# Layernorm statistics of a 32-batch attention and channel-mix kernel: two summing passes on ScalarE in place of VectorE's statistics

## The edit

The mean of each tile is the accumulated sum of x scaled by -1/256 in an ACT pass over 128x256; a second ACT pass accumulates (x - mean)^2. Both write their elementwise output into `rows`, which is overwritten later. VectorE turns the four sums into variance plus epsilon in one small operation in step 3. VectorE's statistics stay for batch 0 only.

```diff
--- before.py
+++ after.py
@@ -91,9 +91,9 @@
         19: [(("k", 1, 2), ("k", 0, 2))],
     }
     ACT_WORK = {
-        0: [("k", 0, 1)],
-        1: [("k", 1, 1)],
-        2: [("copy", 3, -1)],
+        0: [("k", 0, 1), ("mean", 0, 2), ("mean", 1, 2)],
+        1: [("k", 1, 1), ("mean", 2, 2), ("mean", 3, 2)],
+        2: [("copy", 3, -1), ("squares", 0, 2), ("squares", 1, 2), ("squares", 2, 2), ("squares", 3, 2)],
         3: [("v", 0, 1)],
         4: [("v", 1, 1), ("hi_r", 0, 1)],
         5: [("kf", 0, 1), ("hi_r", 1, 1)],
@@ -111,10 +111,10 @@
         19: [("q", 1, 2)],
     }
     DVE_WORK = {
-        0: [("k", 0, 1), ("stats", 0, 2)],
-        1: [("k", 1, 1), ("stats", 1, 2)],
-        2: [("stats", 2, 2), ("stats", 3, 2), ("moments", 0, 2), ("moments", 1, 2), ("moments", 2, 2), ("moments", 3, 2), ("ln", 0, 2)],
-        3: [("mix_r", 0, 1)],
+        0: [("k", 0, 1)],
+        1: [("k", 1, 1)],
+        2: [],
+        3: [("var", 0, 2), ("mix_r", 0, 1)],
         4: [("turned", 2, 0), ("mix_r", 1, 1)],
         5: [("recip", 0, -1)],
         8: [("spread", 0, -1)],
@@ -209,6 +209,7 @@
         stats = sb("stats", [P, TILES, 6], f32)
         mean_var = sb("mean_var", [P, TILES, 2], f32)
         neg_mean = sb("neg_mean", [P, TILES], f32)
+        squares = sb("squares", [P, TILES], f32)
         var_eps = sb("var_eps", [P, TILES], f32)
         rstd = sb("rstd", [P, TILES], f32)
         minus_half = sb("minus_half", [P, TILES], f32)
@@ -227,8 +228,9 @@
         v_cleared = [sem(f"v_cleared{p}") for p in range(2)]
         ones_in = [sem(f"ones_in{p}") for p in range(2)]
         x_loaded, x_used = [sem(f"x_loaded{p}") for p in range(2)], sem("x_used")
-        bn_ready, moments_ready, ln_scalars, rstd_ready, rows_ready = (
-            sem("bn_ready"), sem("moments_ready"), sem("ln_scalars"), sem("rstd_ready"), sem("rows_ready"))
+        bn_ready, moments_ready = sem("bn_ready"), sem("moments_ready")
+        mean_ready, squares_ready, var_ready, rstd_ready, rows_ready = (
+            sem("mean_ready"), sem("squares_ready"), sem("var_ready"), sem("rstd_ready"), sem("rows_ready"))
 
         filled = {(kind, m): sem(f"filled_{kind}{m}") for kind, m, _ in SLOTS}
         drained = {(kind, m): sem(f"drained_{kind}{m}") for kind, m, _ in SLOTS}
@@ -368,7 +370,7 @@
         def _(pool):
             def work(kind, m, p, parity):
                 if kind == "rstd":
-                    pool.wait_ge(ln_scalars, 2 * (p + 1))
+                    pool.wait_ge(var_ready, p + 1)
                     nc.gpsimd.tensor_tensor(rstd[:, :], var_eps[:, :], minus_half[:, :], ALU.pow).then_inc(rstd_ready, 1)
 
                     if has(p - 1):
@@ -493,6 +495,18 @@
                     if has(p - 1):
                         act.wait_ge(x_used, TILES * p)
                     nc.scalar.activation(gate[:, m, :], src[:, :], ACT.Tanh, scale=0.5).then_inc(drained[kind, m], 1)
+                if kind == "mean":
+
+                    act.wait_ge(x_loaded[parity], 16 * (p // 2 + 1))
+                    act.wait_ge(filled["xT", 1], p)
+                    act.wait_ge(rows_ready, TILES * p)
+                    nc.scalar.activation(rows[:, m, :], x_in[parity][:, m, :], ACT.Copy, scale=-1.0 / D,
+                                         accum_out=neg_mean[:, m:m + 1]).then_inc(mean_ready, 1)
+                if kind == "squares":
+                    act.wait_ge(mean_ready, TILES * p + m + 1)
+                    act.wait_ge(var_ready, p)
+                    nc.scalar.activation(rows[:, m, :], x_in[parity][:, m, :], ACT.Square, bias=neg_mean[:, m:m + 1],
+                                         accum_out=squares[:, m:m + 1]).then_inc(squares_ready, 1)
                 if kind == "xT":
 
                     wait(act, x_split, CH * p)
@@ -532,7 +546,7 @@
                     if has(b):
                         exps(b, j)
                     for kind, m, ahead in ACT_WORK.get(j, []):
-                        if has(b + ahead):
+                        if has(b + ahead) and not (kind in ("mean", "squares") and b == -2):
                             work(kind, m, b + ahead, (parity + ahead) % 2)
 
             for n, (name, w) in enumerate(weight.items()):
@@ -595,17 +609,10 @@
                         dve.wait_ge(max_drained[u], GS * (GROUPS * p + m + 1))
                     wait(dve, shift_in[m % 2], 64 * (2 * p + m // 2))
                     nc.vector.transpose(shifts[:, m % 2, :], maxes[:, m % 2, :]).then_inc(maxes_turned[m % 2], 1)
-                if kind == "stats":
-                    dve.wait_ge(x_loaded[parity], 16 * (p // 2 + 1))
-                    nc.vector.bn_stats(stats[:, m, :], x_in[parity][:, m, :]).then_inc(bn_ready, 1)
-                if kind == "moments":
-                    dve.wait_ge(bn_ready, TILES * p + m + 1)
-                    nc.vector.bn_aggr(mean_var[:, m, :], stats[:, m, :]).then_inc(moments_ready, 1)
-                if kind == "ln":
-                    wait(dve, rows_ready, TILES * p)
-                    dve.wait_ge(moments_ready, TILES * (p + 1))
-                    nc.vector.tensor_scalar(neg_mean[:, :], mean_var[:, :, 0], -1.0, None, ALU.mult).then_inc(ln_scalars, 1)
-                    nc.vector.tensor_scalar(var_eps[:, :], mean_var[:, :, 1], EPS, None, ALU.add).then_inc(ln_scalars, 1)
+                if kind == "var":
+                    dve.wait_ge(squares_ready, TILES * p)
+                    dve.wait_ge(rstd_ready, p)
+                    nc.vector.tensor_scalar(var_eps[:, :], squares[:, :], 1.0 / D, EPS, ALU.mult, ALU.add).then_inc(var_ready, 1)
 
             def maxima(b, j, parity):
                 kind, pair = STEPS[j]
@@ -628,7 +635,7 @@
                 for j in range(NS):
                     maxima(b, j, parity)
                     for kind, m, ahead in DVE_WORK.get(j, []):
-                        if has(b + ahead) and not (kind in ("stats", "moments", "ln") and b == -2):
+                        if has(b + ahead) and not (kind == "var" and b == -2):
                             work(kind, m, b + ahead, (parity + ahead) % 2)
                     if b == -1 and j == 3:
                         nc.vector.memset(q_stack[1][:, :, :].bitcast(f32), 0.0).then_inc(stacks_cleared[1], 1)
@@ -638,11 +645,16 @@
             nc.vector.memset(o_inv[:, :, :], 0.0).then_inc(o_inv_cleared, 1)
             nc.vector.memset(maxes[:, :, :], 0.0).then_inc(maxes_cleared, 1)
             nc.vector.memset(q_stack[0][:, :, :].bitcast(f32), 0.0).then_inc(stacks_cleared[0], 1)
+
+            dve.wait_ge(x_loaded[0], 16)
             for t in range(TILES):
-                work("stats", t, 0, 0)
+                nc.vector.bn_stats(stats[:, t, :], x_in[0][:, t, :]).then_inc(bn_ready, 1)
             for t in range(TILES):
-                work("moments", t, 0, 0)
-            work("ln", 0, 0, 0)
+                dve.wait_ge(bn_ready, t + 1)
+                nc.vector.bn_aggr(mean_var[:, t, :], stats[:, t, :]).then_inc(moments_ready, 1)
+            dve.wait_ge(moments_ready, TILES)
+            nc.vector.tensor_scalar(neg_mean[:, :], mean_var[:, :, 0], -1.0, None, ALU.mult).then_inc(mean_ready, TILES)
+            nc.vector.tensor_scalar(var_eps[:, :], mean_var[:, :, 1], EPS, None, ALU.add).then_inc(var_ready, 1)
             for n, (name, w) in enumerate(weight.items()):
                 if n == 2:
 
```

## What the kernel has to compute

```python
# x: (32, 512, 256) float32, 16 heads of 16
def _layernorm(x, axis=-1, eps=1e-05):
    m = jnp.mean(x, axis=axis, keepdims=True)
    v = jnp.var(x, axis=axis, keepdims=True)
    return (x - m) / jnp.sqrt(v + eps)

xn = _layernorm(x, axis=-1)
x = x + _L0_attn_ref(xn, q_proj, k_proj, v_proj, o_proj) + _L0_ffn_ref(xn, W_r, W_k, W_v, mu_r, mu_k)
# attn: causal softmax attention; ffn: sigmoid(W_r.xr) * W_v.(relu(W_k.xk)^2), with xr, xk mixed from xn and xn shifted by one token
```

## The kernel as it stood

| | |
|---|---|
| time, median of 3 runs (lowest to highest) | 1641.06 us (1640.82 to 1641.76) |
| the profiled execution: its own time; its span in the trace | 1644.05 us; 1642.3 us |
| mean granted clock of PE | 0.973 |
| busy: PE, DVE, ACT, POOL | 95%, 86%, 67%, 71% |
| DVE statistics (L600), aggregates (L603), two small scalings (L607, L608), over the span | 50.2, 11.6, 5.4, 5.2 us |
| ACT exponentials (L526), over the span | 655.5 us |
| one accumulator readout by DVE (L621) | 141 ns, 2048 times |

### Profiler output for the unedited kernel

One profiled execution on the slowest core, in us unless ns is written; L12 is line 12 of the kernel. 1 busy time (PEld: TensorE's weight loads), 2 busy tenths in 40 slices (PEclk: granted clock), 3 DMA queues, 4 the chain that ended last, 5 costly groups with the idle time before them and its releaser, 6 DMA issues. The chain is left out here.

```text
span 1642.3 us, 46736 instructions
## 1 busy us (share of the span) xinstructions
PE 1556.9 (95%) x16896; PEld 1139.9 (69%) x16896; DVE 1415.9 (86%) x5106; ACT 1103.3 (67%) x1480; POOL 1163.4 (71%) x1641
## 2 busy tenths in 40 slices
PE   4799999999999999999999999999999999999985
PEld 3667777777777777777777777777777777777634
DVE  6678999989999998999999899989989999998851
ACT  3267776777777777777777777776777777777641
POOL 5467777787777778777777877777787777778521
PEclk9799999999999999999999999999999999999966
DMA  4134454334445433444543344454334445433401
GB/s 135 28 87 105 113 119 102 82 90 103 110 113 119 104 78 91 105 108 113 119 106 82 86 106 106 113 119 103 82 88 105 108 113 119 106 82 73 106 16 34
DMA packets 92710, 159.09 MB, mean 97 GB/s; under 512 B 30016, under 2 KB 62912, under 8 KB 92480
## 3 DMA queue, kind: packets, MB, share of 16 engines
q1 hardware_dynamic: 92480, 156.10, 40.1%
HBM read 18.61 MB, written 16.78 MB: 22 GB/s over the span
## 5 line engine op out<-in xcount | busy, mean ns | idle before, releaser
L621 DVE CUSTOM_DVE_ANT_0 top<-top,causal 128x512 f32<-128x512 f32 (+3 forms) x2048 | 946.8, 519 | 150.8 <-PE top L713 141.2
L526 ACT ACTIVATE probs<-score 128x1024 f32<-128x1024 f32 x640 | 655.5, 1024 | 185.5 <-PE score L730 177.5
L426 POOL TENSOR_SCALAR_AFFINE_SELECT probs<-probs 128x256 f32<-128x256 f32 (+1 forms) x896 | 426.7, 490 | 337.1 <-ACT probs L526 335.9
L713 PE MATMUL top<-k_stack,q_stack 63*128 63x512 f32 (+3 forms) x2048 | 402.6, 350 | 26.2 <-DVE maxes L621 22.1
L713 PEld LDWEIGHTS top<-k_stack,q_stack 63*128 63x128 f32 x2048 | 238.1, 186 | 170.7 <-DVE maxes L621 100.2
L730 PE MATMUL score<-q_stack,k_stack 64*128 64x512 f32 (+3 forms) x2048 | 343.8, 334 | 5.1 <-ACT probs L526 5.1
L753 PE MATMUL attn<-probs,v_ones 128*17 128x512 f32 (+3 forms) x4096 | 333.1, 444 | 0.9 <-POOL probs L426 0.9
L621 DVE DVE_READ_ACCUMULATOR2_ANT maxes<- 128x1 f32 x2048 | 288.3, 141 | 0.0
L730 PEld LDWEIGHTS score<-q_stack,k_stack 64*128 64x128 f32 x2048 | 211.2, 189 | 15.7 <-ACT probs L526 6.7
L806 PEld LDWEIGHTS bank<-w_o,mix_k 64*128 64x128 f32 x1536 | 150.8, 193 | 41.7 <-issue 41.2
L806 PE MATMUL bank<-w_o,mix_k 64*128 64x256 f32 x1536 | 164.6, 289 | 13.1 <-POOL mix_k L392 12.9
(11 more groups left out here) (76 smaller groups left out, 2081.4 us busy)
## 6 DMA issues: line engine op xcount, KB each, us to landing
q_stack<-split_a SPq DMA_DIRECT2D x192, 256.0 KB, 4.5
k_stack<-split_b SPq DMA_DIRECT2D x192, 256.0 KB, 5.9
x_in<-x SPq DMA_DIRECT2D x32, 512.0 KB, 3.9
o_c<-o_cols SPq DMA_DIRECT2D x256, 64.0 KB, 2.4
out<-total SPq DMA_DIRECT2D x32, 512.0 KB, 3.0
q_stack<-shifts SPq DMA_DIRECT2D x512, 2.0 KB
dens<-o_cols SPq DMA_DIRECT2D x128, 8.0 KB
o_inv<-dens SPq DMA_DIRECT2D x64, 16.0 KB
```

The source lines that it names most:

```text
L426: ins = nc.gpsimd.affine_select(out=view, in_=view, compare_op=ALU.is_ge, fill=0.0, base=0, pattern=[[0, view.shape[1]], [1, P]], channel_ ...
L526: nc.scalar.activation(probs[:, (NS * b + j) % NPB, :, :], score[:, :, :], ACT.Exp).then_inc(exp_done, 1)
L621: ins = nc.vector.tensor_tensor_reduce(out=part, in0=part, in1=causal[:, SEQ - keys:SEQ], scale=1.0, scalar=LOWEST, op0=ALU.add, op1=ALU.m ...
L713: ins = nc.tensor.matmul(top[u][:, at:at + keys], qs[rows_of, at_pair, tile * P:(tile + 1) * P], ks[rows_of, at_pair, 0:keys], start=True, ...
```

## Expected

TensorE was taken to set the pace in steps 0 to 4; a 1.7 us stall less 0.15 idle gave 30 x 1.55 = 46 us, so 1688 us, 8 times in 10 between 1662 and 1714.

## Measured

Change in run time: +2.0%.

The changed kernel takes 1675.55 us (median of 4 runs, 1671.75 to 1680.63) against 1641.41 us before (median of 4 runs, 1640.82 to 1643.34): 1.0205 times as long, 95% interval 1.0173 to 1.0237. Its profiled execution took 1671.75 us; the span in the trace is 1669.7 us, at a mean granted clock of 0.981.

A forecast was written before the change was run, and what follows sets the result against it.

The forecast's parts named there:

- TensorE has no room to make a stall up: Steps 0 to 4 of a steady batch: TensorE busy 12.45 of 12.60 us, so only 0.15 us comes off the stall.
- The cost of one pass: Each of ScalarE's eight added passes a batch: about 0.37 us for 256 columns plus a readout near 0.14, estimated 0.5 us.
- The stall: TensorE waits for late exponentials before writing scores: 0.4 us at the first, 1.7 us in all per batch.
- VectorE's relief frees little: Taking about 2.2 us a batch from VectorE gains little, as TensorE has only 0.15 us idle in steps 0 to 4.
- The way to the other side: Delay partly falls into later steps' slack and TensorE's maxima start earlier: 0.3 us a batch net, 1632 us; faster: chance 0.05.

## Afterwards

### Why the prediction was right, and what it mis-sized

**The main cause.** ScalarE runs its instructions in order, and the exponential of each step must free the one score buffer before TensorE can write the next scores. The eight summing passes of a batch stand ahead of the exponentials of steps 1, 2 and 3, and four of them, the squares, in a row ahead of that of step 3. This one starts 8.60 us into the turn instead of 6.65, and TensorE stands idle 1.16 us for it. A steady turn of the 32-batch pipeline grows from 47.84 to 49.06 us. Where turn 30 begins the traces differ by 36.9 us, 36.5 of it from the 30 turns before and 0.5 from ahead of them. Moving two of the squares one step later, with nothing else changed, brought the turn to 48.08 us and the kernel to 1652.95 us. With the eight passes added to the kernel before and VectorE's statistics kept, the turn was 49.06 us as well, so the passes make the loss by themselves.

**TensorE has no room to make a stall up: held.** The prediction read TensorE busy 12.45 of 12.60 us in the first five steps and let each stall pass through to the end, less 0.15 us of idle time. The scores of step 4 started 1.33 us late and the turn grew by 1.22. The 0.11 us between them came back at once: in the kernel before a single matmul of that group had started early, and the products behind the group start 1.21 us late (10.10 us of the turn against 8.89). Nothing was made up behind them, so the size of the 0.15 us was near and its reason was another.

**The cost of one pass: mis-sized.** The prediction put every pass at 0.5 us with its accumulator readout, 0.37 us for 256 columns from the durations of wider passes and the rest from VectorE's readout of 0.14 us. Measured start to start, a mean takes 0.40 us and a square 0.49. The durations in the trace overlap, which the sum left out: a mean lasts 0.42 us, its readout starts 0.32 us after it, and the readout lasts 0.19 us but the next mean starts 0.09 us after it. The Trainium skill, "ScalarE: Activation LUTs", section "What ACT_TABLE_LOAD costs", gives 186 ns plus 0.833 ns a column for an activation with immediate scale and bias, 93 ns more for each pointer operand, and an overlap of 93 ns between neighbours; for 256 columns an estimate from it is 399 and 492 ns. The trace agrees within 4%: 413 ns for the means, which have immediate operands, and 510 for the squares, whose bias is a pointer to the negative mean of each row.

**The stall: right in mechanism, too large.** Through the passes' price the exponential of step 2 was put at 5.5 us of the turn (measured 5.25) and the wait ahead of the scores of step 3 at 0.4 us (they start 0.23 us late). The exponential of step 3 was put at 9.0 us (8.60), and the stall at 1.7 us (1.33). This is the term that was mis-sized: 1.55 us a turn, 46 us in all, where the trace has 1.22 us a turn and 36.5 us over the 30 turns.

**VectorE's relief frees little: held for this change, too little by itself.** The prediction put the relief at 2.2 us a batch and TensorE's room for it at 0.15 us of idle time. With the statistics left out and no passes put in, VectorE's busy time in the first five steps fell by 1.6 us (12.21 to 10.61), as the durations that were summed overlap (one lasts 0.41 us, and the next operation starts 0.33 us after it). The turn was 0.18 us shorter, 1634.39 us in all. VectorE had returned the buffers of the score maxima about 0.2 us late, and TensorE's stretched matmuls had counted as busy. In the changed kernel the relief is there (VectorE starts the maxima of step 2 at 6.29 us of the turn instead of 6.50), but TensorE's wait for the exponential covers it: with the passes added and the statistics kept, the turn is the same 49.06 us.

**The way to the other side: did not happen.** It had the delay fall into slack and the relief give 0.3 us a turn. With the four means alone, and no variances taken, the delay does fall into slack: the turn was 0.14 us shorter than before and the kernel took 1634.61 us. Of the kernels that take both sums none was faster than the kernel before; the nearest, with two squares moved, took 0.24 us a turn more.

**The last turn was not foreseen.** 1641.06 + 36.9 us would be 1678; the median was 1675.55. The profiled execution spent 70.67 us in its last turn at a granted clock of 0.80, where the kernel before spent 79.93 at 0.63. The change does not explain that: with the same passes added to the kernel before, the last turn had 0.57 and 81.94 us, and single runs of the kernel before took 1633.82 us at a mean clock of 0.983 and 1645.08 us at 0.970. So part of the distance to the forecast is luck, some 2 us in the median and more in the traced execution.

### What to carry to other kernels

When work moves to an engine with spare time, ask where its stream has the gap, not how much is idle in all: here ScalarE was busy 67% of the time, and four passes of 0.49 us in a row ahead of one exponential, with four shorter ones ahead of them, cost 1.22 us a turn, while two of the four moved one step later brought that to 0.24. Compute for each displaced instruction when the bounding engine wants its result, and spread the new work so that none is late. A busy share of 99% on the bounding engine can still hide waits within a group of matmuls, and when two waits overlap, removing one gains nothing while the other stands: VectorE's relief was worth 0.18 us a turn alone and nothing beside the late exponentials.

### What the runs showed of the hardware

- ScalarE's readout of its accumulator is an instruction of its own, 193 to 199 ns long in the trace, of which about 0.09 us adds to the stream: a mean's activation starts at 869.59, its readout at 869.91, the next mean at 870.00.
- The mean granted clock of the last turn, a mix of 1.00 (2.4 GHz) and 0.50 (1.2 GHz), differed between executions with the same 342 matmuls: 0.80 in 70.67 us, 0.63 in 79.93 us, and with the passes added to the kernel before, in the window from 1598.56, 0.57 in 81.94 us:

```profile
1598.56:1680.50 81.94, 55.80 (x342) 32.40 (x342) 25.88 (x89) 25.45 (x29) 16.89 (x32) 0.57 0.11 25
```

In this turn TensorE has no projections left and waits between short groups: it is busy 42.12 of 70.67 us at 0.80, while in the turn ahead of it, busy 44.41 of 46.63 us, it was granted 1.00. What decides between these values from run to run was not tried.
